# Vision tower on one core: masks as strip products, class token added on copying out, two largest among the logits, narrower pair products, a new order

### What is the reference?

```python
h = concat([cls_tok, patches(x) @ W], axis=1)        # 64 x 17 x 256
# layer 0: attention, 16 heads, then a block with a second, causal attention (rotary)
h = h + attention0(layernorm(h))
y = layernorm(h); y = layernorm(y + causal_attention(y))
p = softmax(y @ gate_w.T + gate_b)                   # 8 experts
y = y + sum over the top two of p of (p * expert(y)) # then layernorm, and h = h + y
# layer 1: mixture of linear-attention memories, then a mixture of 8 gated experts
rw, sel = top_k(softmax(x @ w_gate), 2); rw = rw / rw.sum()      # 4 memories
S_t = S_(t-1) * exp(g_t) + k_t v_t ;  o_t = q_t S_t              # per memory, and one shared
w, e = top_k(softmax(x @ Wr), 2); w = w / w.sum()                # 8 experts of 512
h = h + shared_expert(x) + sum(w * expert_e(x))
```

### Which lines change?

Five things. The mask of a bank was a product of a 128-row identity with the mask; now each bank has its own strip of 32 rows, of which 23 (7 for the sequences, 16 for the causal steps) build the mask as a low-rank product. The class token was a one-row product ahead of the patch products; now VectorE adds it where it copied. The two largest were found among the probabilities; now among the logits, and the probabilities are scaled afterwards. The pair products, whose columns were filled to 96, have 28. All numbers of `PLACES` are new. The first expert's load waits for the last group's statistics instead of its patch product.

```diff
-FILL_A = 96
-    "tok": [("w_tok", FC * E), ("cls", E), ("is_cls", TOK)],
+    "tok": [("w_tok", FC * E), ("cls_rows", E)],
 PLACES = {
     "pe": {
-        "begin_first": (182.9, 548, 550.8, 579, 612.2),
+        "begin_first": (187.2, 519, 573.5, 669.2, 692.6),
...
-            for u in UU:
-                sp.wait_ge(tok_used[u], PAIRS)
+            sp.wait_ge(stats["a"], nth(PAIRS - 1, 0, 1, 1))
...
-                mm(PS[u][:TOK, 2, 0:E], C["is_cls"][0:1, :], C["cls"][0:1, :], start=True, stop=False)
                 for c in range(FC):
                     last = mm(PS[u][:TOK, 2, 0:E], xp[u][:, c * TOK:(c + 1) * TOK], C["w_tok"][:, c * E:(c + 1) * E],
-                              start=False, stop=(c == FC - 1))
+                              start=(c == 0), stop=(c == FC - 1))
...
-                        mm(view(PS[u][:tk, b, :], 0, [TOK, 4], [1, tk]), identb[:, :tk],
-                           view(masks[:], k * TOK, [0, 4], [1, tk]), start=True, stop=False)
+                        strip = slice(32 * b, 32 * b + 32)
+                        mm(view(PS[u][:tk, b, :], 0, [TOK, 4], [1, tk]), masks[strip, 0:tk],
+                           view(masks[strip], (1 + k) * TOK, [0, 4], [1, tk]), start=True, stop=False)
...
-                                n = min(FILL_A, (CAP - t) * QH)
+                                n = QH
...
-                        n = min(FILL_A, (S - t) * QH)
+                        n = QH
...
-            def top_two(own, u, tk, half, value, n, p):
+            def two_largest(own, u, tk, half, n, x):
                 own.wait()
-                own.mark(V.tensor_reduce(mxs[u][:tk, :], lg[u][:tk, 0:n], AX.X, ALU.max))
+                own.mark(V.max(mx8[u][:tk, :], x[u][:tk, :]))
                 own.wait()
-                TS(d8[u][:tk, 0:n], lg[u][:tk, 0:n], mxs[u][:tk, :], None, ALU.subtract).then_inc(logits[half], 1)
-                yield
-                dve.wait_ge(softmaxed[half], value)
-                own.mark(V.reciprocal(rsum[u][:tk, :], ssum[u][:tk, :]))
-                own.wait()
-                own.mark(TS(p[u][:tk, 0:n], p[u][:tk, 0:n], rsum[u][:tk, :], None, ALU.mult))
-                own.wait()
-                own.mark(V.max(mx8[u][:tk, :], p[u][:tk, :]))
-                own.wait()
-                own.mark(V.max_index(ix[u][:tk, :], mx8[u][:tk, :], p[u][:tk, :]))
+                TS(d8[u][:tk, 0:n], x[u][:tk, 0:n], mx8[u][:tk, 0:1], None, ALU.subtract).then_inc(logits[half], 1)
+                own.mark(V.max_index(ix[u][:tk, :], mx8[u][:tk, :], x[u][:tk, :]))
...
+            def inverse_sum(own, u, tk, half, value):
+                dve.wait_ge(softmaxed[half], value)
+                own.mark(V.reciprocal(rsum[u][:tk, :], ssum[u][:tk, :]))
...
-                own.mark(V.tensor_copy(h[u][:TOK, :], PS[u][:TOK, 2, 0:E]))
+                own.mark(TT(h[u][:TOK, :], PS[u][:TOK, 2, 0:E], C["cls_rows"][:TOK, :], ALU.add))
...
-                yield from top_two(own, u, tk, "f", nth(i, 0, 1, u), NE0, pr)
-                wait()
-                TT(cw[u][:tk, :], c0[u][:tk, :], c1[u][:tk, :], ALU.add).then_inc(c_ready, 1)
+                two_largest(own, u, tk, "f", NE0, lg)
+                mark(TS(c0[u][:tk, :], C["eight"][:tk, :], ixf[u][:tk, 0:1], None, ALU.is_equal))
+                wait()
+                mark(STT(c1[u][:tk, :], C["eight"][:tk, :], ixf[u][:tk, 1:2], c0[u][:tk, :], ALU.is_equal, ALU.add))
+                yield
+                inverse_sum(own, u, tk, "f", nth(i, 0, 1, u))
+                wait()
+                STT(cw[u][:tk, :], pr[u][:tk, :], rsum[u][:tk, :], c1[u][:tk, :], ALU.mult, ALU.mult).then_inc(c_ready, 1)
```

More of the change, by code:

```diff
@@ L137 @@
-        "shared": (-8, -4.6, -1.2, 8.2, 9.1, 15.9, 25.3, 26.2, 33, 42.4, 43.3, 53.2),
+        "begin_first": (187.2, 519, 573.5, 669.2, 692.6),
+        "front_first": (-443, -270.1, -269.6, -243.4, -235.4, -210, -162.9, -126.3, -11.1, -11.1, -11.1, 27.7, 37.7, 107.7,
+                        133.5, 152, 159.4, 184.7, 195.3, 223.9, 233.1, 237.1, 241.6, 248.5, 276, 393.9),
+        "back": (-275.4, -270.2, -250.3, -231.8, -231.8, -158.1, -134.6, -122.7, -41.4, 9.1, 22.6, 34.1, 36.2, 36.2,
+                 36.2, 60.8, 75.4, 104.6, 115.2, 119.3, 133.4, 142.3, 172, 178.9, 195.3, 204.3),
@@ new lines @@
+        "begin": (322.6, 510.2, 520.7, 521.2, 684.8),
+        "front": (-435.4, -315.3, -192.8, -183.5, -182.2, -165.3, -133, -31.2, 1.6, 26.1, 47.4, 62.5, 66.7, 155.1,
+                  178.5, 179.6, 179.6, 179.6, 228.4, 239.5, 258, 286.6, 329.1, 351.7, 438.7, 438.7),
+        "route": (259.6, 288.2, 345.7),
+        "back_mid": (-319, -203.3, -157.6, -149.5, -147.3, -45, -28.5, 18, 18.5, 32.8, 71, 90.1, 92.6, 103.3, 108.9, 127.3,
+                     136.8, 137.7, 146.2, 191.7, 192.5, 192.5, 192.9, 198.9, 247.6, 273.3),
@@ new lines @@
+        "front_last": (-517.3, -514.3, -260.7, -149.4, -133.4, -48.4, 1.6, 23.8, 48.3, 109.2, 114.9, 140.5, 140.5, 200.5,
+                       201.2, 202.4, 202.4, 226.9, 232.4, 269, 274.1, 304.8, 346.3, 381.5, 416.1, 465.8),
+        "route_mid": (276.5, 290.7, 392.6),
+        "back_last": (-36.9, -17.1, -17.1, -13.1, 0.8, 2.1, 2.1, 2.8, 2.8, 2.8, 10.1, 10.6, 10.6, 20.4, 20.9, 35.9, 35.9,
+                      35.9, 45.4, 46, 47.2, 47.2, 49.9, 49.9, 69.3, 88.2),
+        "route_last": (88.3, 88.3, 88.3),
@@ L138 @@
+        "shared": (-64.4, -58.4, -52, -3.4, 1.5, 26.3, 50.2, 54.1, 62.7, 77.5, 88.2, 183.3),
     },
     "act": {
[L140 to L157, removed]
+        "begin_first": (119.9, 164.2),
+        "front_first": (-442.8, -423.3, -405.1, -264.5, -256, -193.6, -186.8, -169, -169, -148.7, -146, -118.8, -106.2, -94.9,
+                        -34.9, -24.7, -0.9, 65.8),
@@ new lines @@
+        "back": (-200.3, -198.2, -197.3, -112.2, -96.4, -90, -59.2, -56.8, -16.8, 10.6, 32.8, 54.5, 58.1, 74.7, 77.2,
+                 82.6, 84.5, 114.2, 133.2),
+        "begin": (239.8, 316.6),
+        "front": (-452.4, -198.5, -186.4, -172.2, -149.4, -72.5, 12.8, 72.7, 83.4, 85.3, 87.7, 92.2, 97.8, 114.6, 115.4,
+                  145.2, 163.7, 195),
+        "route": (171.2, 186.6),
+        "back_mid": (-344.2, -313.2, -311.7, -217.9, -165.8, -147.8, -136.8, -136.8, -130.2, -130.2, -123.3, -106.7, -106,
+                     -101.1, -90.1, -90.1, -62.3, -55.5, 35),
@@ L158 @@
+        "front_last": (-483.6, -374.6, -256.7, -221.6, -183.2, -137.3, -121.8, -97.9, -73.4, -56.6, -56.6, -14.5, -12.4,
+                       -12.1, -11.6, -3.7, 48.8, 121.4),
+        "route_mid": (51.6, 119.7),
+        "back_last": (-149.5, -97, -69.8, -42.5, -32.8, -27.9, -26, -25.2, -21.2, -11.9, -11.3, 4.2, 4.2, 4.2, 4.6, 7.7,
+                      24.8, 44, 68.9),
+        "route_last": (69, 89.4),
+        "shared": (-107, -59.5, -49.4, -18.6, 39.4, 46.2, 85.3, 112.5),
     },
     "pool": {
-        "begin_first": (115.7,),
@@ L161 @@
[L161 to L169, removed]
@@ L170 @@
-        "route_last": (49.9,),
+        "begin_first": (97.2,),
+        "front_first": (-419.6, -223.1, -190.7, 52.8, 125.9, 382.5),
+        "back": (-415.5, -385.9, -280.4, -263.8, -214.5, -210.4, -159.1, -101.5, -74.8, 52.4),
+        "begin": (-31.9,),
+        "front": (-413.9, -412.4, -313.2, -72.5, 108.6, 112.4),
+        "route": (52.5,),
+        "back_mid": (-426.3, -371.4, -341.4, -254.9, -252.3, -235.4, -207.3, -147, -29.2, -11.4),
+        "front_last": (-468.6, -349.3, -144.3, -20.7, 157.3, 197.7),
@@ L171 @@
+        "route_mid": (13.3,),
+        "back_last": (-114.7, -76.6, -15.3, 7.9, 22.6, 72, 93.9, 108.5, 111.9, 157),
+        "route_last": (157.1,),
         "shared": (),
@@ L173 @@
     "dve": {
[L174 to L190, removed]
+        "begin_first": (551, 596.8, 700.4, 700.4),
+        "front_first": (-515.3, -491.8, -475.5, -438.7, -251, -218.7, -214.9, -199.2, -189.1, -184.6, -172.2, -154, -112.7,
+                        -60.4, -21.5, 148.6, 195, 220.7, 266.5, 359, 371.2, 399, 400, 638.3, 649.8, 783.9),
@@ new lines @@
+        "back": (-442.9, -386.1, -341.3, -298.5, -256.9, -240.3, -234.2, -156.2, -46.9, 24.2, 110.6, 152.5, 239, 335.4,
+                 368.5, 396.5),
+        "begin": (531.9, 578.8, 729.6, 804.2),
+        "front": (-508.4, -409.5, -362, -350.4, -281.7, -249.7, -248.1, -171.5, -66.2, -34.9, 94.9, 94.9, 104.9, 134.2,
+                  237.3, 333.2, 345.6, 352, 452.2, 481.3, 503.1, 503.1, 559, 679.1, 710, 817),
+        "route": (523.4, 539.7, 646.8),
+        "back_mid": (-422.2, -402.8, -365, -323.4, -244.5, -143.7, -96.3, -80.8, -73.7, -65, -39.4, 42.6, 172.8, 266.3,
+                     472.9, 548.8),
@@ new lines @@
+        "front_last": (-445.1, -428.3, -369.4, -362.5, -349.3, -265.3, -220.9, -97.5, -46.5, -41.9, -17.4, -17.4, -17.4,
+                       23.6, 116.9, 138.6, 251.4, 317.6, 425.5, 566.2, 740, 752.2, 855.9, 904.8, 1061.4, 1195.3),
+        "route_mid": (625.5, 690.9, 874.6),
```

(61 more changed lines are left out.)

### What does the profiler show before the change?

How to read it: one execution, slowest core, us unless ns; L and a number is a source line. 1 busy time by engine, 2 the same in 40 slices (tenths; PEclk the granted TensorE clock), 3 DMA queues, 4 the chain that set the end, 5 groups by cost and what they waited for, 6 DMA issues and landing times. The chain is left out here.

```text
span 979.1 us, 17392 instructions
## 1 busy us (share of the span) xinstructions
PE 835.2 (85%) x6398; PEld 598.3 (61%) x6398; DVE 552.4 (56%) x1626; ACT 361.9 (37%) x1000; POOL 193.5 (20%) x238
## 2 busy tenths in 40 slices
PE   5678988987988987988878989889889599999991
PEld 4446757756756746746747747756557466566690
DVE  1346666575577575576665676673473454444434
ACT  1324414514515415416305425324233145555540
POOL 2001312221222222222212223123122100000035
PEclk9879999999999999999998999998799899999996
DMA  9850000001000000000010000020046021111113
GB/s 377 320 185 17 2 1 11 1 6 38 2 2 10 2 14 29 2 11 2 1 42 1 2 11 2 1 75 2 1 182 280 3 97 49 42 45 44 33 49 105
DMA packets 24966, 51.32 MB, mean 52 GB/s; under 512 B 3936, under 2 KB 20896, under 8 KB 23344
## 3 DMA queue, kind: packets, MB, share of 16 engines
q1 hardware_dynamic: 20896, 44.10, 12.6%
q0 software_dynamic: 3840, 4.49, 1.7%
q10 hardware_dynamic: 144, 1.57, 0.4%
HBM read 34.20 MB, written 15.93 MB: 51 GB/s over the span
## 5 line engine op out<-in xcount | busy, mean ns | idle before, releaser
L1537 PE MATMUL ps<-arena,xsT 128*128 x192 | 90.3, 592 | 0.0
L482 PE MATMUL ps<-arena,xT 128*119 128x256 f32 (+1 forms) x240 | 73.5, 434 | 15.1 <-DVE xT L1215 10.9
L599 PE MATMUL ps<-arena,xT 128*119 128x512 f32 (+1 forms) x160 | 85.6, 663 | 0.3 <-DVE area L1260 0.3
L1043 POOL TENSOR_TENSOR rstd<-ve,roots 119x1 f32<-119x1 f32 (+1 forms) x60 | 35.0, 583 | 254.7 <-DVE ve L1128 254.4
L1207 DVE TENSOR_REDUCE mxh<-ps 119x4 f32<-119x476 f32 (+1 forms) x80 | 45.6, 604 | 34.7 <-PE ps L553 21.6
L846 ACT ACTIVATE xT<-ps 128x238 f32<-128x238 f32 x70 | 25.7, 368 | 99.5 <-PE ps L466 99.5
L883 ACT ACTIVATE area<-ps,mxh 119x119 f32<-119x119 f32 (+1 forms) x160 | 39.8, 355 | 51.9 <-DVE mxh L1207 51.9
L482 PEld LDWEIGHTS ps<-arena,xT 128*119 128x119 f32 (+1 forms) x240 | 41.4, 193 | 27.6 <-DVE xT L1215 13.7
L883 ACT ACTIVATE arena<-ps,mxh 119x119 f32<-119x119 f32 x160 | 42.6, 387 | 36.8 <-DVE mxh L1207 36.8
L1663 POOL DMA_INDIRECT token_rows<-expert_out,posu x20 | 22.5, 1125 | 169.7 <-DMA expert_out<-y 163.9
L1537 PEld LDWEIGHTS ps<-arena,xsT 128*128 128x128 f32 x192 | 34.6, 190 | 24.2 <-issue 23.0
(11 more groups left out here) (326 smaller groups left out, 1856.8 us busy)
## 6 DMA issues: line engine op xcount, KB each, us to landing
arena<-in_experts SPq DMA_DIRECT2D x8, 1536.0 KB, 10.0
expert_rows<-zeros SPq DMA_DIRECT2D x8, 1152.0 KB, 11.8
arena<-in_l SPq DMA_DIRECT2D x1, 3882.0 KB, 27.2
arena<-in_patches SPq DMA_DIRECT2D x10, 357.0 KB, 4.1
xs<-expert_rows SPq DMA_DIRECT2D x24, 128.0 KB, 2.0
expert_out<-y SPq DMA_DIRECT2D x24, 128.0 KB, 1.7
arena<-in_l SPq DMA_DIRECT2D x1, 2789.0 KB, 12.6
arena<-in_l0f SPq DMA_DIRECT2D x1, 2700.0 KB, 18.5
```

The source lines that it names most:

```text
L482: last = mm(PS[u][:tk, bank, 0:n], xT[u][:, (at + c) * TOK:(at + c) * TOK + tk], w[:, c * n:(c + 1) * n], start=(c == 0), stop=(c == KC - 1))
L599: last = mm(PS[u][:tk, 1 + j % 3, :], xT[u][:, c * TOK:c * TOK + tk], C["w_exp0"][:, c * NE0 * E + j * 512:c * NE0 * E + (j + 1) * 512], s ...
L1043: G.tensor_tensor(rstd[u][:tk, :], ve[u][:tk, :], roots[:tk, 0:1], ALU.pow).then_inc(rstd_ready[half], 1)
L1537: last = mm(PS[u][:, 1 + p, :], xsT[u][:, c * 128:(c + 1) * 128], view(arena[:], e_at + (p * KC + c) * FF, [1, FF]), start=(c == 0), stop= ...
```

### How fast was the old version?

| | before |
|---|---|
| median of three runs | 982.64 us |
| the profiled execution | 980.97 us, span 979.1 us |
| TensorE (PE) busy | 835.2 us, 85% |
| weight loads (PEld) | 598.3 us, 61% |
| VectorE (DVE) busy | 552.4 us, 56% |
| ScalarE (ACT) busy | 361.9 us, 37% |
| GpSimd (POOL) busy | 193.5 us, 20% |
| mean granted TensorE clock | 0.943 |

### What happened to the run time?

Change in run time: -3.8%.

The changed kernel takes 944.27 us (943.12 to 947.41, four runs) against 982.61 us in the same comparison: ratio 0.962, 95% interval 0.959 to 0.9649. The profiled execution took 947.41 us, span 945.6 us.

What follows compares the result with a forecast made beforehand. TensorE was taken to bound the kernel where the change acts; masks, class token, pair products and the two largest sum to 27 us, three to four fifths reaching the end, giving 961 us, with 941 to 977.

Steps and rivals of the forecast that it cites:

- TensorE bounds the kernel there: Between 150 and 300 us TensorE is busy 128.95 of 150.00 us; work it drops should mostly come off the time.
- The sum: TensorE time expected to be saved by masks, class token, pair products and the search for the two largest: 27 us.
- Pair products: In each group, 28 columns instead of 96 save 1.3 us, weight loading becoming the limit; 13 us at most, 9 taken.
- the 13 us: Most that narrower products of the pairs could save, at 1.3 us a group in ten groups; 9 were taken.
- Masks and class token: Eighty masks on strips, in twenty sets of four, save 9 to 13 us; dropping the class token's product about 5 us.
- Three to four fifths of the sum: Share of the 27 us of TensorE time expected to reach the end, as VectorE and ScalarE chains shrink less.
- Finding the two largest among the logits: Takes five short VectorE steps out from behind the exponential; TensorE has other work there, so 2 us at most.
- The new order may keep more or less: The changed order may alter how much of the saved TensorE time reaches the end; no size given.
- The way to the other side: Granted clock falls from 0.97 to 0.91 over some 450 us, about 27 us; with new waits 988 us; slower 0.09.

### Why was the prediction right in direction and short in size?

The prediction said 961 us, with 941 to 977. The measured 944.3 us lies near the lower end: 38 us came off where 22 were forecast.

The main cause of the measured outcome (982.6 to 944.3 us) is the narrower pair products, with a little under half of the gain. Put alone into the kernel before, they bring it to 964.9 us (ratio 0.9834, 0.9785 to 0.9884); made wide again in the changed kernel, they cost 17.9 us (962.1 us). Narrow products, strips and the added class token together make 958.4 us. The last 14 us come from the new order, but only together with the new way to the two largest.

**TensorE bounds the kernel there, so what it no longer does comes off the time: right.** Its busy time fell from 835.2 to 808.0 us and the span by 33.5 us. The sum was put at 27 us, 2 of them for the two largest, which are not TensorE's work; its busy time fell by 27.2 us. That these agree is luck: pair products, masks and class token fell by 35 us in all (20, 8 and 7), and the rest of TensorE's work took some 8 us more, at a mean granted clock of 0.92 instead of 0.943.

**Pair products: mis-sized, 9 us taken (13 at most), 20 measured.** The prediction held that the load of the weights becomes the limit, at about 0.85 ns a column, for both kinds. Groups of PE in the changed kernel by shape (line, shape, records, busy us and mean ns of one), first the products of the shared memory, then those of the memories:

```profile
L731 PE MATMUL ps<-arena 128*35 128x28 f32 x50 | 2.5, 195 | 0.0
L731 PE MATMUL ps<-arena 128*63 128x28 f32 x40 | 3.1, 218 | 0.0
L731 PE MATMUL ps<-arena 128*91 128x28 f32 x40 | 4.1, 245 | 0.0
L731 PE MATMUL ps<-arena 128*119 128x28 f32 x40 | 5.0, 265 | 0.0
...
L720 PE MATMUL ps<-arena 128*21 128x28 f32 x120 | 3.5, 190 | 0.0
L720 PE MATMUL ps<-arena 128*42 128x28 f32 x120 | 4.3, 204 | 0.0
L720 PE MATMUL ps<-arena 128*63 128x28 f32 x120 | 5.1, 218 | 0.0
```

Records of one width follow one another in runs, of ten or eight for the shared memory and of twelve for the memories, and busy time runs to the end of a run's last record (190 to 265 ns long), so busy time by the count is more than a record costs. By the starts of single records in the trace, those of the shared memory follow at 34, 57, 81 and 104 ns with weights 35, 63, 91 and 119 columns wide, all with 28 columns to multiply: the weights set the time, at 0.83 ns a column, as predicted, and a set of 34 takes 2.40 us (predicted 2.2, before 3.10). Before, with 96 columns, they followed at 82 ns with weights of 35, 63 and 91 columns alike. The Trainium skill, page "TensorE: Matmul & The Clock Gate", section "LDWEIGHTS (loading the stationary operand)", puts a load at its columns divided by 1.2 in ns, which is 29 ns for 35 and 99 ns for 119 columns; the trace agrees, with about 5 ns more at each width.

For the memories the records start in twos, 6 or 7 ns apart, and the next two follow 27, 40 and 58 ns after the first at 21, 42 and 63 columns. So two records with weights 63 columns wide cost what one costs for the shared memory (58 and 57 ns). The products of two memories take turns here, and their results go to opposite halves of the partitions; that this is what lets two loads pass in the time of one fits the program, but was not tried alone. A set of 36 takes 0.93 us by the starts of the rows (72 in 1.86), where 1.3 were predicted. The load rate of the prediction held; the step that failed is that every load was taken to follow the one before it, in the memories' products too. Another 4 of the 13 us had been taken off without a reason. Busy time fell from 33 to 20 us for the memories and from 33 to 26 us for the shared one, 20 us in all.

**Masks and class token, 14 to 18 us taken: right as their own busy time, of which about 8 us reached the end.** In one piece four masks take 0.24 us as predicted (0.96 before), and the busy time of the masks fell from 20.2 to 12.4 us, that of the class token by 7.4, 15 us together. But added to the kernel that has the narrow pair products, both together bring only 964.9 to 958.4 us, by the ratios to before 0.8% or 8 us (2 to 14 by their intervals), and TensorE as a whole is busy only 8 us less (819.0 to 811.0) at a mean granted clock of 0.918 where it was 0.935. In the new order the masks alone are worth about 11 us (955.5 us with them put back), so the size stays loose. One of four sets also stands at the head of the loop, where it gains next to nothing. Timeline of PE of the changed kernel there:

```profile
348.29 0.38 PE L546 MATMUL ps<-masks 32*119 32x476 bf16 x1 [1.92 <-issue]
350.96 0.66 PE L546 MATMUL ps<-masks 32*119 32x476 bf16 x3 [2.29 <-issue]
...
353.98 0.66 PE L464 MATMUL ps<-pack_route,xn 119*128 119x119 f32 x2 [0.77 <-DVE xn L1130]
```

TensorE now stalls 2.29 us between the first and the second mask, for no engine's result (with identity masks too), and then waits less for VectorE's normalized rows (0.77 us, where such a wait was up to 5.0 us before). From the first mask to the product behind that wait it is 5.7 to 6.3 us, where it was 5.7 to 7.0: the head of the loop stays nearly as long, whatever the masks take.

**Three to four fifths of the sum reach the end, because chains on VectorE and ScalarE hold the rest: wrong, too little.** The three parts that spare TensorE work, put into the kernel before, brought 24 us by their ratio (0.9754 of 982.6) for a fall in busy time of 24.2 us (835.2 to 811.0): all of it. TensorE's idle time in the loop over the pairs did not grow (70.7 and 71.0 us).

**Finding the two largest among the logits, 2 us at most: right by itself, wrong in what it allows.** With the old order it brings 958.4 to 957.4 us, nothing that can be told apart. With the new order it decides: there TensorE asks earlier for the choice of experts; the choice stands ready 2.1 us ahead with the new way, and with the old one TensorE waits 1.1 us for it in each group of the loop, falls to 1.2 GHz behind seven of the eight waits, and the kernel takes 975.7 us instead of 944.3. The prediction priced the two parts one by one, where they have a price only as a pair.

**The new order may keep more or less: left without a size, it brought 13 us, nearly none of it in the loop over the pairs.** Against the changed kernel with the old order (957.4 us) the loop is the same within 1.2 us. The start ahead of the loop is 4.4 us shorter and the stretch of the last pair behind it 5.6, with TensorE's busy time 2.9 and 8.5 us shorter for nearly the same records at a higher granted clock (0.79 to 0.84 and 0.82 to 0.86). Which moves in the order raise the clock there was not isolated.

**The way to the other side, a lower granted clock: real, but small.** In the loop it fell from 0.96 to 0.94, not to 0.91. Windows of the changed kernel from the stall at the loop's head on, then the second and third of before from there:

```profile
348.30:353.30 5.00, 2.62 (x20) 1.65 (x20) 1.05 (x4) 0.00 (x0) 0.54 (x1) 0.70 0.51 153
353.30:358.30 5.00, 3.86 (x13) 3.10 (x14) 3.06 (x13) 3.27 (x13) 0.00 (x0) 0.50 0.01 3
358.30:363.30 5.00, 4.80 (x31) 4.34 (x29) 2.70 (x13) 3.15 (x11) 0.50 (x1) 0.77 0.00 0
```

```profile
370.26:375.26 5.00, 3.61 (x14) 2.97 (x15) 3.37 (x11) 3.98 (x17) 0.00 (x0) 0.71 0.00 2
375.26:380.26 5.00, 5.00 (x82) 4.85 (x84) 3.87 (x18) 3.95 (x13) 0.00 (x0) 0.95 0.00 0
```

After the idle head (2.62 of 5 us busy) the clock is at 1.2 GHz for a whole window and back at full speed only in the fourth. Before, it fell there too, for less time at two of the three heads inside the loop and as long at the third. With the old way to the two largest put back alone (975.7 us) the predicted mechanism shows in full: there the loop's clock is 0.91, and 19.3 of its 30.2 us more are TensorE's busy time for the same records. The Trainium skill, page "TensorE: Matmul & The Clock Gate", section "HAM oscillation — how this bites in real kernels", tells of a kernel whose engine falls to the slow clock again after each wait and starts its next work cold; the trace agrees, with 0.50 behind the loop's head, though not behind every wait: one of the eight waits of 1.1 us left the next four products at full speed.

### What carries over to other kernels?

Where TensorE bounds a stage and its products are narrow, read the time from one record's start to the next against the width of the weights and of the data: filling columns up to a fixed number costs time where the weights load faster than the columns pass (82 ns a record with 96 columns, 34 to 81 with 28, at the same weights), and products that take turns between two halves of the partitions can load two in the time of one (58 ns for two with 63 columns of weights). Price a new order and a shorter chain together: each alone was worth nothing or was a loss in the loop here, since an early reader pays only when its value is early too. When TensorE waits a little more, look at its busy time as well, because the clock behind the wait can cost more than the wait (19.3 us against 10.9 here).

### What did the runs show of the hardware?

- A wait of 1.1 us for VectorE, with another of 0.35 us behind it, was followed by 10 us at half the clock (0.51 and 0.50 in the two windows), in which four 512-column products took 3.77 us instead of 1.98. Of eight such waits in the loop seven were followed by slower products (2.56 to 3.77 us) and one was not (1.98).
- Records of f32 products with 28 columns started 34, 57, 81 and 104 ns apart with weights 35, 63, 91 and 119 columns wide. Where the products took turns between two halves of the partitions, two records started every 27, 40 and 58 ns with weights 21, 42 and 63 columns wide.
- At the head of the loop TensorE stood 1.2 to 1.7 us before the change without waiting for any engine's result. In all six kernels without the class token's product it stood a second time, 2.3 to 3.8 us, between the first and the second mask, with strips and with identity masks alike; in the kernel before and in the one with only the pair products narrow, which still have that product, it did not. These six also have the later load of the first expert; which of the two moves this second stall was not tried alone.
